# First unit of an attention and feed-forward kernel: key, query and square work in another order, and more zero products

### Which function is being tuned?

```python
# per batch element: x is 2048 x 1024, 8 heads of 256, keys and values of rank 64
x = x + attn(layernorm(x)); x = x + ffn(layernorm(x))
def attn(x):
    q = (x @ Wq.T).reshape(b, t, 8, 256)
    kv_latent = x @ Wkv_down.T                     # rank 64
    k = (kv_latent @ Wk_up.T).reshape(b, t, 8, 256)
    v = (kv_latent @ Wv_up.T).reshape(b, t, 8, 256)
    attn = softmax(einsum('bqhd,bkhd->bhqk', q, k) / 16)
    return einsum('bhqk,bkhd->bqhd', attn, v).reshape(b, t, 2048) @ Wo.T
def ffn(x):
    h = silu(x @ (w_gate / 127).T) * (x @ (w_up / 127).T)
    return h @ (w_down / 127).T
```

### What was edited?

The third block's keys are made in one piece before step 7, and its turn comes after step 8. On VectorE the fourth block's squares go ahead of the third block's key scaling, and its centring ahead of the copy of the third block's turned keys. ScalarE's squares of the fourth block come a step earlier. The turn of the fourth block's keys comes after step 12, the fold of the second pair's query weights right behind it (it was after step 13), and the queries of the second unit are made in halves after steps 14 and 15. There are 34 zero products at the start where there were 28, and 8 new ones before the first fold.

```diff
--- before.py
+++ after.py
@@ -26,7 +26,7 @@
 INV127 = 1.0 / 127.0
 SC_ATTN = 1.0 / 16.0
 EPS = 1e-5
-N_WARM = 28
+N_WARM = 34
 
 
 SQ_ACT = (1024, 2048, 0, 1024)
@@ -499,6 +499,7 @@
             kv_turn(0)
             first_mean(1)
             first_mean_sq(1)
+            keep_busy(8)
             e.wait_ge(v_var, 1)
             e.wait_ge(a_msq, 1)
             e.wait_ge(v_mb, 1)
@@ -513,30 +514,30 @@
                     e.wait_ge(v_var, 2)
                     e.wait_ge(v_mb, 2)
                     e.wait_ge(a_msq, 2)
+                if h == 7:
+                    kv(2)
                 if h == 8:
                     e.wait_ge(v_var, 3)
                     first_mean(3)
-                    kv_turn(2)
                 if h == 12:
                     kv(3)
-                    kv_turn(3)
                 attend(0, h)
                 if h in (1, 2):
                     e.wait_ge(v_wat, 2)
                     first_mean(2, 4 * h - 4, 4 * h)
                 if h in (3, 4):
                     first_mean_sq(2, 4 * h - 12, 4 * h - 8)
-                if h in (6, 7):
-                    kv(2, 4 * h - 24, 4 * h - 20)
+                if h in (8, 12):
+                    kv_turn(h // 4)
                 if h in (9, 10):
                     e.wait_ge(v_kvt, 3)
                     first_mean_sq(3, 4 * h - 36, 4 * h - 32)
-                if h == 13:
+                if h == 12:
                     e.wait_ge(v_kvt, NTB)
                     e.wait_ge(v_var, NTB)
                     fold_q(1)
-                if h == 15:
-                    queries(1, M0)
+                if h in (14, 15):
+                    queries(1, M0, 4 * h - 56, 4 * h - 52)
 
 
             for u in range(1, NPAIR):
@@ -784,7 +785,6 @@
                     square_mean(2)
                 if s == 6:
                     rstd(2)
-                if s == 7:
                     square(3)
                 if s == 8:
                     square_mean(3)
@@ -853,6 +853,8 @@
                 e.wait_ge(a_sq, min(tb + 1, 2) + tb // 3)
                 e.wait_ge(v_sq, tb + 1)
                 centre(tb)
+                if tb == 3:
+                    kv_turn(2)
                 e.wait_ge(p_sq, tb + 1)
                 e.wait_ge(a_msq, tb + 1)
                 e.scalar_tensor_tensor(out=var_t, in0=MSQ1[tb], scalar=EPS, in1=var_t,
@@ -968,9 +970,8 @@
             kv_turn(1)
             square(2)
             first_chain(2)
+            square(3)
             kv(2)
-            square(3)
-            kv_turn(2)
             first_chain(3)
             kv(3)
             kv_turn(3)
```

### Where does the old version spend its time?

One profiled execution on the slowest core, in us unless ns is written; L12 is line 12 of the kernel. 1 busy time (PEld: TensorE's weight loads), 2 busy tenths in 40 slices (PEclk: granted clock), 3 DMA queues, 4 the chain that ended last, 5 costly groups with the idle time before them and its releaser, 6 DMA issues.

```text
span 825.2 us, 13942 instructions; the slowest of 8 cores (821.9 to 825.2 us)
## 1 busy us (share of the span) xinstructions
PE 801.0 (97%) x4656; PEld 369.6 (45%) x4656; DVE 342.0 (41%) x409; ACT 330.2 (40%) x389; POOL 150.8 (18%) x201
## 2 busy tenths in 40 slices
PE   7899999999999998999999999999999999999998
PEld 2333344554545543444444444444444444444444
DVE  2745557676786888542222222222112222222222
ACT  1568899999999983331111110000111111110000
POOL 8000002455355481211101010001210100000000
PEclk8999999999999999899999999999999999999999
DMA  8999950000000030096312220000932221001223
GB/s 120 165 204 188 254 158 19 1 2 2 2 2 1 2 52 0 12 142 102 47 31 45 33 45 8 1 0 2 168 49 40 37 42 25 1 1 70 100 101 139
DMA packets 18880, 49.78 MB, mean 60 GB/s; under 512 B 1792, under 2 KB 2432, under 8 KB 17792
## 3 DMA queue, kind: packets, MB, share of 16 engines
q0 software_dynamic: 13824, 32.12, 25.0%
q1 hardware_dynamic: 4992, 16.78, 5.6%
HBM read 72.61 MB, written 8.39 MB: 98 GB/s over the span
## 4 chain that ended last, share of the span: by engine, by line
PE 92%; DVE 3%; issue 2%; DMA 1%; ACT 1%; POOL 0%; DVEq 0%; ACTq 0%; POOLq 0%
PE pm L746 20%; PE pu L409 14%; PE ps L679 13%; PE ps L684 13%; PE ps L385 8%; PE pu L679 7%; PE pu L684 6%; PE pm L455 3%; PE pm L444 2%; DMA xh<-x 1%; PE pm L290 1%; PE pm L372 1%; PE pm L297 1%; PE pm L483 1%; DVE xh L890 1%
## 5 line engine op out<-in xcount | busy, mean ns | idle before, releaser
L775 ACT ACTIVATE att<-ps 128x1024 bf16<-128x1024 f32 x256 | 245.4, 1029 | 22.6 <-PE ps L385 19.6
L746 PE MATMUL pm<-hid,att 128*128 128x512 bf16 x756 | 163.5, 379 | 0.0
L409 PE MATMUL pu<-att,kvt 64*128 64x512 bf16 x1024 | 152.8, 376 | 0.4
L805 ACT ACTIVATE kva<-ps 128x512 bf16<-128x512 f32 x64 | 38.1, 596 | 244.4 <-PE ps L679 244.4
L746 PEld LDWEIGHTS pm<-hid,att 128*128 128x128 bf16 x756 | 74.0, 98 | 89.2
L385 PE MATMUL ps<-att,kva 64*128 64x512 bf16 x512 | 104.9, 378 | 6.8 <-DVE att L919 2.6
L1034 DVE SCALAR_TENSOR_TENSOR hid<-ps,kva 128x512 bf16<-128x512 f32 x64 | 44.1, 690 | 158.6 <-PE ps L684 157.8
L1077 DVE TENSOR_TENSOR xr<-pm,xr 128x512 f32<-128x512 f32 x63 | 43.6, 692 | 119.6 <-PE pm L746 119.6
L409 PEld LDWEIGHTS pu<-att,kvt 64*128 64x128 bf16 x1024 | 58.0, 93 | 42.2 <-issue 26.8
L385 PEld LDWEIGHTS ps<-att,kva 64*128 64x128 bf16 x512 | 32.0, 93 | 65.5 <-issue 54.5
L679 PE MATMUL ps<-xh,wgu 128*128 128x512 bf16 x256 | 60.5, 379 | 0.0
(11 more groups left out here) (129 smaller groups left out, 748.2 us busy)
## 6 DMA issues: line engine op xcount, KB each, us to landing
xr<-x SPq DMA_DIRECT2D x4, 2048.0 KB, 15.7
out<-xr SPq DMA_DIRECT2D x7, 1024.0 KB, 4.4
att<-wd POOLq DMA_DIRECT2D x24, 256.0 KB, 11.7
xh<-x POOLq DMA_DIRECT2D x4, 1024.0 KB, 21.0
xr<-wq POOLq DMA_DIRECT2D x8, 512.0 KB, 40.4
hid<-wo POOLq DMA_DIRECT2D x8, 512.0 KB, 68.2
wgu<-wg POOLq DMA_DIRECT2D x12, 256.0 KB, 4.1
wgu<-wu POOLq DMA_DIRECT2D x12, 256.0 KB, 4.9
```

Source lines behind the costliest of these rows:

```text
L409: m = e.matmul((UA, UB)[hd], kvt[ROWS[r], kc * 192 + hd * 64:kc * 192 + hd * 64 + 128], PT[s % NP][ROWS[r], hd * 512:(hd + 1) * 512], star ...
L746: m = e.matmul((M0, M1)[i % 2], WD[:, c * 1024 + o * 128:c * 1024 + (o + 1) * 128], hid_at(c, tb), start=(c == 0), stop=(c == NHALF - 1))
L775: e.activation(PT[s % NP], PS[s % 2], AF.Exp, scale=SC_ATTN).then_inc(a_exp, 1)
L805: e.activation(SILU[n % 4], GU[n % 3][0], AF.Silu, scale=INV127).then_inc(a_silu, 1)
```

### How fast was the old version?

| | |
|---|---|
| time, median of 3 (lowest to highest) | 826.3 us (825.13 to 827.88) |
| profiled execution: time, span of its slowest core (5) | 826.85 us, 825.2 us |
| spans of the eight cores | 821.9 to 825.2 us |
| TensorE busy, share of the span | 801.0 us, 97% |
| VectorE, ScalarE busy | 342.0 us (41%), 330.2 us (40%) |
| mean granted TensorE clock, core 5; other cores | 0.991; 0.994 to 0.998 |

### What was predicted before the run?

TensorE was taken to bound the kernel, with short waits for VectorE in the first unit. The terms 1.75 + 1.0 - 0.4 + 0.7 gave about +3.1 us: 829.4 us predicted, range 827.3 to 831.8, slower 0.64.

### What happened to the run time?

Run time went up by 0.67%.

The changed kernel takes 832.7 us where the kernel before, run beside it, takes 827.0 us: the ratio is 1.0067, 95% interval 1.0055 to 1.0079, about 5.5 us slower. The direction was forecast; the size was not, and 832.7 us lies above the range. Each of the two medians counts one slow execution of six (897.8 and 944.0 us), while the ratio goes by the fast executions alone.

The account below looks back on a forecast made before the run.

Parts of the forecast that it names:

- The first pause: Before the fourth block's mean of squares, TensorE waits 1.9 us for the third block's key copy; about +1.75 us.
- The fold: Directly behind the turn of the fourth block's keys, it must wait for their copy; about +1.0 us.
- The queries in halves: Second unit: halving the queries leaves its wait for them, because the second half is still last; no term in the sum.
- The start: Six more zero products shorten core 5's gap, but core 0's wait for query weights takes most; about -0.4 us.
- The clock: Behind the new pause of 1.9 us before the fourth mean of squares, some core's clock may drop; an estimated +0.7.

### Why the sign was right and the size was wrong

**The main cause.** Two copies of VectorE came onto TensorE's path in the first of the 16 attention units, which also holds the first layernorm. The fourth block's mean of squares is written to the PSUM bank that the third block's turned keys lie in, and the copy that empties this bank was put behind a cast and a centring of 2.29 us, so TensorE idled 2.24 us. The fold of the next query weights was put directly behind the turn of the fourth block's keys, and TensorE idled 1.26 us for the copy of these. With both put back and the rest of the change kept, the kernel took 826.5 us, the time of the kernel before (ratio 0.9996, 0.9987 to 1.0006); as changed it took 832.7 us. Of the 5.5 us lost, about 3 are the two waits and about 2.6 are work at half clock behind them: with products filling the two pauses and the waits left in place the kernel took 830.1 us.

**The first pause: right in kind, somewhat short.** The forecast was a pause of 1.9 us and +1.75 us on the path; the pause was 2.24 us. On core 0 the first unit (from its first scores to those of the second) took 31.57 us with both waits and their pauses filled, and 29.53 us with the fold's wait alone, both at full clock, so the first wait is worth 2.04 us. The mechanism was read from the order on VectorE and the shared bank, and held.

**The fold: about right.** The forecast was +1.0 us. With only the copy put back, core 0 at full clock took 29.53 us for the first unit, against 28.51 us in the kernel before and 28.78 us with the fold put back too: +1.02 us, of which 0.75 come from the fold's place.

**The queries in halves: right.** The forecast was that the second unit's wait for them stays; it is 1.05 us before and after.

**The start: about right in the sum.** The forecast was that six more zero products warm the first mean, and that the wait for the query weights takes nearly all of it, leaving -0.4 us. The first mean fell from 3.57 to 1.89 us on core 5, while on core 0 the first fold moved from 28.30 to 28.27 us, still released by the weights, and core 5's first scores from 34.36 to 34.34 us. With both orders put back and the zero products kept, the time was 0.3 us under that of the kernel before, less than the measurement resolves.

**The clock: the step that failed.** The forecast took half clock behind the first pause as something that "some core" may show, and put +0.7 us into the sum, a figure that no row stood behind; behind the second pause it put none. It measured about 2.6 us, roughly 1 to 4 by the intervals of the changed kernel and of the one with filled pauses. In the profiled execution six of eight cores had a granted clock under 1.00 between 44 and 70 us, three of them behind both pauses. Cores of one execution show the price: with the second pause alone, one core at full clock took 29.53 us for the first unit and one with a half-clock stretch 30.95 us; with both pauses, one at full clock took 31.52 us and one with two such stretches 34.59 us. So a stretch cost about 1.4 us, and two about 3.1. That the slowest core sets the time explains little of the miss: from filled pauses to the changed kernel the span rises by 2.4 us as the mean of all cores (826.5 to 829.0, over the executions that the ratio goes by), and by 2.6 us on the slowest cores (828.1 to 830.8). The sum with measured terms, 2.04 + 0.75 + 2.6 - 0.3 = 5.1 us, is close to the measured 5.5. The kernel before already held the warning: core 2 waited 2.83 us for the query weights, its clock was 0.50 from 27 to 30 us and its fold took 1.87 us where other cores took 1.09.

Half clock here is the lower of two levels, granted clock 0.50 or 1.2 GHz, entered after TensorE had idled and left while it worked. The Trainium skill, page "TensorE: Matmul & The Clock Gate", section "HAM oscillation — how this bites in real kernels", describes this pattern: a wait for data between groups of matmuls makes the next group start slow, each time anew. Its waits are put at about 3 to 5 us; here 2.24 and 1.26 us were enough. This trace agrees on three cores: on the slowest of them the clock was 0.57 in four microseconds behind each of the two pauses and 1.00 between them. It does not agree on the other five, of which three slowed behind one pause and two behind none.

**What is left open.** Why some cores keep full clock behind the same pauses was not settled, and which cores do is known from one profiled execution of each kernel only: behind the first pause four of eight slowed in the changed kernel, and all eight with the fold put back. The slowest core of the profiled execution also waited 0.99 us for the third block's tokens and ran at 0.50 from 36 to 38 us. Such a wait also appears before, on core 3 (0.46 us); whether the change makes it longer was not tested.

### What carries over to other kernels?

Before moving a copy behind other work, ask what next writes the buffer that it empties: a copy out of a shared accumulator bank releases the engine that fills the bank, however little its own result is needed. When a new pause of the matmul engine is forecast, price it as its length plus the slow work that may follow, for every pause and not only the longest; here one slow stretch cost about 1.4 us, and most cores had at least one. A pause that can't be avoided can be filled with products that nobody reads, which here gave back 2.6 us; not making the pause gave back all 5.5.

### What did the runs show of the hardware that was not expected?

The half clock can begin when the pause is already over. On core 6 of the changed kernel the first products behind the first pause still ran at full clock, and the slow work came only after them:

```profile
50.06 1.02 PE L297 MATMUL pm<-xr,avg 128*128 128x512 bf16 x4 [2.24 <-DVE kvt L903]
51.02 0.39 PE L385 MATMUL ps<-att,kva 64*128 64x512 bf16 x2
51.24 1.39 PE L409 MATMUL pu<-att,kvt 64*128 64x512 bf16 x6
52.56 1.89 PE L297 MATMUL pm<-xr,avg 128*128 128x512 bf16 x4
```

With only the copy of the third block's turned keys put back, core 5 was at 0.50 from the end of the fold's wait on, for the three microseconds in which TensorE was fully busy. A wait of 1.26 us, with one of 1.19 us shortly before it, was enough for this on four of eight cores (0.92 from 48 to 70 us). With the fold put back too, a wait of 0.48 us after one of 1.19 us left all eight cores at 1.00.
